# Codes and scales of each weight block in one DRAM row per partition, loaded by one transfer

### What does this kernel compute?

```python
def _mxfp4_matmul(x, codes, scales, block_size=32):
    w = codes * jnp.repeat(scales, block_size, axis=0)
    return x @ w

mod = (silu(c) @ wmod).reshape(16, 6, 1, -1)
sa, ca, ga, sb, cb, gb = ...                       # slices of mod; ga, gb kept at least 0.25 in size
h = layernorm(x) * (1 + ca) + sa                   # x: 16 x 256 x 256
q, k, v = (_mxfp4_matmul(h, ...) + b for q, k, v)  # 256 -> 16 heads of 128
attn = softmax(q @ k.T / sqrt(128))
x = x + ga * (_mxfp4_matmul(attn @ v, wo_codes, wo_scales) + bo)
h = layernorm(x) * (1 + cb) + sb
h = square(relu(h @ ternary(W_fc).T))              # 256 -> 1024
x = x + gb * (rms_norm(h) @ ternary(W_proj).T)
```

### Which lines change?

Codes and scales of a block are laid side by side in one array of 128 rows of 1024 values (512 codes, then 512 scales); the scale rows are repeated 32 times in DRAM ahead of the launch. A staging buffer is one tile twice as wide, at the same total size, and a block comes in one transfer of 512 KB in place of two of 256 KB. Products and splits read the halves of that tile.

```diff
--- before.py
+++ after.py
@@ -177,7 +177,7 @@
 SPLIT_JOBS = [sum(kind in "qkv" for kind, _ in JOBS[:j + 1]) for j in range(len(JOBS))]
 
 
-def build_adaln_block(nc, x, codes, scales, biases, bo, w_fc, w_proj, c_t, wmod, out):
+def build_adaln_block(nc, x, blocks, biases, bo, w_fc, w_proj, c_t, wmod, out):
 
 
 
@@ -226,8 +226,7 @@
         w2T = own("w2T", [P, HC, D], F32R)
         tern_region = [w1_at, top[0]]
         late_at = top[0]
-        w_stage = [own(f"w_stage{b}", [P, GW], F32) for b in range(NST)]
-        s_stage = [own(f"s_stage{b}", [P, GW], F32) for b in range(NST)]
+        w_stage = [own(f"w_stage{b}", [P, 2 * GW], F32) for b in range(NST)]
         tern = [own(f"tern{b}", [P, GW], F32) for b in range(2)]
         tern_abs = [own(f"tern_abs{b}", [P, GW], BF16) for b in range(2)]
         tern_sign = [own(f"tern_sign{b}", [P, GW], BF16) for b in range(2)]
@@ -373,9 +372,7 @@
             def load_block(i):
                 m, g = BLOCKS[i]
                 wait(sp, w_lo, i - NST + 1)
-                sp.dma_start(w_stage[i % NST][:, :], codes[m][g]).then_inc(w_in[i % NST], 16)
-                rows = scales[m][g].unsqueeze(1).to_broadcast([P // BLOCK, BLOCK, GW])
-                sp.dma_start(s_stage[i % NST][:, :], rows).then_inc(w_in[i % NST], 16)
+                sp.dma_start(w_stage[i % NST][:, :], blocks[m][g]).then_inc(w_in[i % NST], 16)
 
             def load_tern(k):
                 wait(sp, t_abs, 2 * (k - 1))
@@ -436,8 +433,9 @@
             def product(i):
 
                 b = i % NST
-                pool.wait_ge(w_in[b], 32 * (i // NST + 1))
-                pool.tensor_tensor(w_stage[b][:, :], w_stage[b][:, :], s_stage[b][:, :], ALU.mult).then_inc(w_prod, 1)
+                pool.wait_ge(w_in[b], 16 * (i // NST + 1))
+                pool.tensor_tensor(w_stage[b][:, 0:GW], w_stage[b][:, 0:GW], w_stage[b][:, GW:2 * GW],
+                                   ALU.mult).then_inc(w_prod, 1)
 
             for b in range(B):
                 pool.wait_ge(ln1_var, b + 1)
@@ -512,7 +510,7 @@
                         act.wait_ge(out_done, max(POS[h, b] for h in (h0, h1) for b in range(B)) + 1)
                     else:
                         act.wait_ge(job_ready, max(JOB_AT[m, h] for h in (h0, h1)) + 1)
-                act.activation(w[m][HI][g % NRING[m]][:, :], w_stage[i % NST][:, :], ACT.Copy,
+                act.activation(w[m][HI][g % NRING[m]][:, :], w_stage[i % NST][:, 0:GW], ACT.Copy,
                                scale=HD ** -0.5 if m == "q" else 1.0).then_inc(w_hi, 1)
 
             act.wait_ge(c_in, 16)
@@ -642,7 +640,7 @@
             def split_weights(i):
                 m, g = BLOCKS[i]
                 dve.wait_ge(w_hi, i + 1)
-                dve.scalar_tensor_tensor(w[m][LO][g % NRING[m]][:, :], w_stage[i % NST][:, :],
+                dve.scalar_tensor_tensor(w[m][LO][g % NRING[m]][:, :], w_stage[i % NST][:, 0:GW],
                                          HD ** -0.5 if m == "q" else 1.0, w[m][HI][g % NRING[m]][:, :].bitcast(F32),
                                          ALU.mult, ALU.subtract).then_inc(w_lo, 1)
 
@@ -660,8 +658,9 @@
             for b in range(B):
                 ln_apply(0, b, x_in, xn1, 0, ln1_rstd, xn1_ready)
 
-            dve.wait_ge(w_in[0], 32)
-            dve.tensor_tensor(w_stage[0][:, :], w_stage[0][:, :], s_stage[0][:, :], ALU.mult).then_inc(w_prod, 1)
+            dve.wait_ge(w_in[0], 16)
+            dve.tensor_tensor(w_stage[0][:, 0:GW], w_stage[0][:, 0:GW], w_stage[0][:, GW:2 * GW],
+                              ALU.mult).then_inc(w_prod, 1)
 
             dve.wait_ge(mod1_ps_ready, 1)
             ps = t_ps[:, 0:2 * DC * B].rearrange("p (k d b) -> p k d b", k=2, d=DC)
@@ -1019,13 +1018,18 @@
         return np.ascontiguousarray(array.reshape(shape).transpose(order))
 
 
+    def block_rows(codes, scales):
+
+        return np.concatenate([codes, np.repeat(scales, BLOCK, axis=1)], axis=2)
+
     shared = {}
     for m in "qkv":
-        shared[f"w{m}_codes"] = rows(a[f"w{m}_codes"], DC, P, G, VG * HD, order=(2, 1, 0, 3)).reshape(G, P, GW)
-        shared[f"w{m}_scales"] = rows(a[f"w{m}_scales"], DC, P // BLOCK, G, VG * HD,
-                                      order=(2, 1, 0, 3)).reshape(G, P // BLOCK, GW)
-    shared["wo_codes"] = rows(a["wo_codes"], G, VG, P, D, order=(0, 2, 1, 3)).reshape(G, P, GW)
-    shared["wo_scales"] = rows(a["wo_scales"], G, VG, P // BLOCK, D, order=(0, 2, 1, 3)).reshape(G, P // BLOCK, GW)
+        shared[f"w{m}_blocks"] = block_rows(
+            rows(a[f"w{m}_codes"], DC, P, G, VG * HD, order=(2, 1, 0, 3)).reshape(G, P, GW),
+            rows(a[f"w{m}_scales"], DC, P // BLOCK, G, VG * HD, order=(2, 1, 0, 3)).reshape(G, P // BLOCK, GW))
+    shared["wo_blocks"] = block_rows(
+        rows(a["wo_codes"], G, VG, P, D, order=(0, 2, 1, 3)).reshape(G, P, GW),
+        rows(a["wo_scales"], G, VG, P // BLOCK, D, order=(0, 2, 1, 3)).reshape(G, P // BLOCK, GW))
     shared["biases"] = np.concatenate([rows(a[f"b{m}"], H, HD, order=(1, 0)) for m in "qkv"], axis=1)
     shared["bo"] = np.ascontiguousarray(a["bo"].reshape(1, D))
     shared["w_fc"] = rows(a["W_fc"].T, DC, P, HID // GW, GW, order=(0, 2, 1, 3)).reshape(TP // 2, P, GW)
@@ -1042,7 +1046,7 @@
     ins = {name: nc.dram_tensor(name, value.shape, mybir.dt.from_np(value.dtype), kind="ExternalInput").ap()
            for name, value in maps[0].items()}
     out = nc.dram_tensor("out", (P, TC, D), F32, kind="ExternalOutput").ap()
-    build_adaln_block(nc, ins["x"], {m: ins[f"w{m}_codes"] for m in "qkvo"}, {m: ins[f"w{m}_scales"] for m in "qkvo"},
+    build_adaln_block(nc, ins["x"], {m: ins[f"w{m}_blocks"] for m in "qkvo"},
                       ins["biases"], ins["bo"], ins["w_fc"], ins["w_proj"], ins["c_t"], ins["wmod"], out)
     result = run_bass_kernel_spmd(nc, maps, core_ids=list(range(CORES)))
     per_core = [result.results[core]["out"].transpose(1, 0, 2).reshape(B, S, D) for core in range(CORES)]
```

### Where does the old version spend its time?

How to read it: one execution, slowest core, us unless ns; L and a number is a source line. 1 busy time by engine, 2 the same in 40 slices (tenths; PEclk the granted TensorE clock), 3 DMA queues, 4 the chain that set the end, 5 groups by cost and what they waited for, 6 DMA issues and landing times.

```text
span 236.9 us, 4035 instructions; the slowest of 8 cores (226.7 to 236.9 us)
## 1 busy us (share of the span) xinstructions
PE 204.4 (86%) x1341; PEld 183.5 (77%) x1341; DVE 163.8 (69%) x301; ACT 136.9 (58%) x327; POOL 117.4 (50%) x108
## 2 busy tenths in 40 slices
PE   8667897379776999999999995999699999995992
PEld 5546686347765998898998984898599999995982
DVE  2445468527949247989779895588946879869594
ACT  2053376435655417589577774685466777683870
POOL 3113444365165236589576639517934315227571
PEclk9875699958999659999999998899999999999795
DMA  5844784333845131524604843162000000000002
GB/s 101 235 163 133 211 250 144 129 126 67 186 156 164 76 133 53 138 87 126 166 14 59 199 149 132 42 144 101 25 3 0 0 3 1 4 0 0 0 3 89
DMA packets 11852, 22.57 MB, mean 95 GB/s; under 512 B 1204, under 2 KB 1718, under 8 KB 11832
## 3 DMA queue, kind: packets, MB, share of 16 engines
q1 hardware_dynamic: 11832, 22.32, 33.7%
HBM read 21.79 MB, written 0.53 MB: 94 GB/s over the span
## 4 chain that ended last, share of the span: by engine, by line
PE 35%; DMA 22%; DVE 15%; POOL 9%; issue 7%; SPq 5%; ACT 5%; DVEq 0%; POOLq 0%; ACTq 0%
DMA s_stage<-wq_scales 10%; DMA s_stage<-wk_scales 9%; PE y_ps L948 5%; PE s_ps L913 4%; PE o_ps L934 4%; PE t_ps L922 4%; PE a_ps L874 4%; DMA s_stage<-wv_scales 3%; SPq L376 3%; POOL w_stage L440 3%; PE b_ps L874 2%; POOL prob L453 2%; PE a_ps L886 2%; DVE wk_lo L645 2%; PE b_ps L886 2%
## 5 line engine op out<-in xcount | busy, mean ns | idle before, releaser
L440 POOL TENSOR_TENSOR w_stage<-w_stage,s_stage 128x512 f32<-128x512 f32 x31 | 42.0, 1359 | 55.4 <-DMA s_stage<-wk_scales 20.8
L453 POOL TENSOR_TENSOR prob<-prob,row_inv 128x512 f32<-128x512 f32 x32 | 35.7, 1121 | 33.6 <-DVE row_inv L742 33.6
L561 ACT ACTIVATE prob<-s_ps,neg_max 128x256 f32<-128x256 f32 x64 | 29.6, 470 | 14.7 <-PE t_ps L922 10.0
L922 PE MATMUL t_ps<-ident,prob 128*128 128x128 f32 x128 | 20.9, 289 | 17.1 <-POOL prob L453 16.5
L745 DVE TENSOR_TENSOR pT_lo<-t_ps,pT_hi 128x512 fp32r<-128x512 f32 x32 | 21.8, 682 | 15.9 <-ACT pT_hi L567 15.8
L567 ACT ACTIVATE pT_hi<-t_ps 128x512 fp32r<-128x512 f32 x32 | 19.1, 597 | 23.1 <-PE t_ps L922 23.1
L922 PEld LDWEIGHTS t_ps<-ident,prob 128*128 128x128 f32 x128 | 15.2, 146 | 20.7 <-POOL prob L453 18.3
L737 DVE TENSOR_REDUCE neg_max<-s_ps 128x2 f32<-128x512 f32 x32 | 21.7, 682 | 3.3 <-PE s_ps L913 3.3
L913 PE MATMUL s_ps<-kT_hi,qT_hi 128*128 128x256 f32 x64 | 20.2, 315 | 0.3 <-DVE kT_lo L694 0.3
L750 DVE SCALAR_TENSOR_TENSOR oT_lo<-o_ps,bias,oT_hi 128x256 fp32r<-128x256 f32 x32 | 15.2, 475 | 6.2 <-ACT oT_hi L572 6.1
L572 ACT ACTIVATE oT_hi<-o_ps,bias 128x256 fp32r<-128x256 f32 x32 | 15.2, 473 | 6.8 <-PE o_ps L934 6.0
(11 more groups left out here) (184 smaller groups left out, 571.1 us busy)
## 6 DMA issues: line engine op xcount, KB each, us to landing
w_stage<-wq_codes SPq DMA_DIRECT2D x8, 256.0 KB
s_stage<-wq_scales SPq DMA_DIRECT2D x8, 256.0 KB
w_stage<-wk_codes SPq DMA_DIRECT2D x8, 256.0 KB
s_stage<-wk_scales SPq DMA_DIRECT2D x8, 256.0 KB
w_stage<-wv_codes SPq DMA_DIRECT2D x8, 256.0 KB
s_stage<-wv_scales SPq DMA_DIRECT2D x8, 256.0 KB
w_stage<-wo_codes SPq DMA_DIRECT2D x8, 256.0 KB
s_stage<-wo_scales SPq DMA_DIRECT2D x8, 256.0 KB
```

Of the source, the lines that this page charges most:

```text
L440: pool.tensor_tensor(w_stage[b][:, :], w_stage[b][:, :], s_stage[b][:, :], ALU.mult).then_inc(w_prod, 1)
L453: pool.tensor_tensor(prob[:, n % 2, :, :], prob[:, n % 2, :, :], row_inv[:, n % 2, :].unsqueeze(2).to_broadcast([P, QC, S]), ALU.mult).the ...
L561: e = act.activation(prob[:, n % 2, q, :], s_ps[n % 2][:, q * S:(q + 1) * S], ACT.Exp, bias=neg_max[:, n % 2, q:q + 1], accum_out=row_sum[ ...
L922: mm = pe.transpose(t_ps[:, k * S + q * P:k * S + (q + 1) * P], prob[:, n % 2, q, k * P:(k + 1) * P], ident[:, :])
```

### What were the times without the change?

| what | value |
|---|---|
| time, median of 2 runs | 237.79 us (235.76 to 239.82) |
| profiled execution: its own time, and the span of its slowest core | 238.67 us, 236.9 us |
| spans of the 8 cores in it | 226.7 to 236.9 us |
| mean granted TensorE clock of the 8 cores | 0.911 to 0.951 |
| busy share PE, VectorE, ScalarE, GpSimd | 86%, 69%, 58%, 50% |
| chain that ended last: PE, DMA, VectorE, GpSimd | 35%, 22%, 15%, 9% |
| GpSimd's idle time ahead of the weight products (L440), x31 | 55.4 us, all ended by DMA of scales |
| PE's idle time ahead of transposes (L922), ended by GpSimd's normalising | 16.5 us in 7 waits |
| DMA: bytes, share of the 16 engines | 22.32 MB, 33.7% |

### What was predicted before the run?

Weight-block loading was taken as the bound where the change acts. Gains of 6, 5, 3.5 and 2 us sum to 16.5, less about 1 for new waits: 237.8 - 15.5 = about 222 us, range 214 to 231.

### What happened to the run time?

The edit saved 10.8% of the run time.

The kernel after takes 211.35 us (median of 11 runs, 210.63 to 211.9) against 237.05 us for the kernel before beside it (10 runs). The ratio is 0.892, with a 95% interval of 0.890 to 0.895, so it is faster by 25.7 us. Its profiled execution took 210.63 us, with cores from 205.8 to 208.8 us.

A forecast was written before the change was run, and what follows sets the result against it.

The forecast's parts named there:

- the two rates in the queue: Rows of the load queue: codes near 330 GB/s on all engines, scales at 95 to 105 GB/s on about four.
- The waits of the two early stretches: At 34:47 and 63:76: 6 us back of PE's 8.7 us idle, plus 5 us from the granted clock.
- The late part: Loading stretches between 128 and 162 us, estimated at a third of the earlier two, give 2 us.
- The time of a block: Loading of each weight block where the change acts: 1.9 us expected instead of 3.3 us.
- The start: One 12.8 us chain wait for scales behind queued blocks gives about 3.5 us; layer norm and modulation bind soon after.
- New waits behind the old ones: Waits coming up behind, on softmax and on GpSimd, take about 1 us from the gain.

### Why the direction was right and the size was missed

**The main cause** of the 25.7 us is that the scale transfers ran on four of the 16 DMA engines, because their source was a broadcast with an outer dimension of four rows. With plain scale rows, and still two transfers, the kernel took 212.57 us against 236.91 us for the one before: 24.3 us. Some 19 of these come already with a broadcast of 8 or 16 outer rows (217.77 and 217.59 us), in which rows are still read 16 and 8 times; the other 5 come only with plain rows. The trace follows the outer dimension: four rows gave two tenths of the engines and about 100 GB/s, eight gave five tenths and 181 to 199 GB/s, and with 16 and with 128 nine tenths and more were busy. The reverse test is as plain: one merged, plain 512 KB transfer with an outer dimension of four ran at about 100 GB/s and took the kernel to 280.17 us (one run). The Trainium skill, page "DMA: Bandwidth & Descriptors", section "Why a DMA increments its semaphore by 16 and not by 1", says that the engines used are the largest number up to 16 that divides the sizes of the slowest dimension (above size 1) of both access patterns; these runs, with 4, 8, 16 and 128, agree.

**The forecast** read this mechanism from the two rates in the queue, and it held. Forecast was 222 us with a range of 214 to 231; measured was 211.35 us, below the range. The step that failed is the size of the gain on the path: 11 us were entered for the early loading part, which gave 17.4, and 2 us for the late one, which gave 7.0. Between the slowest cores of the two traces that is 11.4 us of the 12.6 us by which the profiled gain of 28.1 us passed the 15.5 us of the sum. The terms of the sum one by one:

- **The waits of the two early stretches, the largest miss.** The forecast had found 8.7 us in which PE idled and 7.6 us that the low clock cost behind them. It entered 6 and 5 of these, and gave no reason for leaving out the other 5.3 us. Cut at equal work, the part from the first normalising of the softmax to that of unit 9 went from 43.8 + 17.1 = 60.9 us to 30.6 + 12.9 = 43.5 us: 17.4 us. PE's idle time within it fell from 12.0 to 1.5 us, so by 10.5 where 6 were entered, and its busy time from 48.9 to 42.0 us, so by 6.9 where 5 were entered. The granted clock of the two stretches of this part was 0.92 and 0.70 before, and 1.00 after; at these, 32.9 x 0.08 + 16.0 x 0.30 = 7.4 us is what the clock cost, an estimate that covers the 6.9. So nearly all of the idle time and of the clock loss came back. The 12.0 us also hold idle time outside the two stretches that had been looked at.
- **The late part, from 124 us on.** It was entered at 2 us, as a share of the earlier gain, without a row of its own. From there to the end, with 715 matmul records of PE in both traces, the kernel went from 112.5 to 105.5 us: 7.0 us. PE's idle time gave 3.9 us (12.4 to 8.5) and its busy time 3.1 us (100.1 to 97.0), while the granted clock rose from 0.95 to 0.99. Here too the low clock behind the waits had cost about as much as the waits.
- **The time of a block** was sized well. It was put at 1.9 us, from 285 GB/s with all engines busy. The kernel after moved its loads at 299 GB/s when all engines are counted busy, 1.75 us for a block, and a block alone in the queue took some 2 us. Only the best slices reached 382 to 437 GB/s.
- **The start**: 3.5 us forecast, 3.8 us found.
- **New waits behind the old ones**, 1 us forecast, do not show. The stretch of 31 us in the middle, already at the full clock before, kept its length to within 0.1 us.
- **The spread of the cores.** The forecast worked on the slowest core alone and did not ask why it was slowest. Before, the eight cores took 226.7 to 236.9 us, mean 230.4; after, 205.8 to 208.8 us, mean 207.5. The mean fell by 22.9 us, and the slowest core's distance from it from 6.5 to 1.3 us, which is another 5.2 us of the profiled 28.1.

A simpler reading of the page before would have come nearer: the chain held DMA for 22% of 236.9 us = 52 us. At 1.9 us for a block instead of 3.3 that is 52 x 1.4 / 3.3 = 22 us less, or 216 us, before any gain from the clock. That it comes near here is one case, and no rule.

**What merging adds.** One transfer in place of two, with plain rows in both, was ahead by 1.2 us in one comparison and by 1.8 us in another, with intervals that overlap. It is at most a small part of the gain.

**What stays open.** Sixteen outer rows, each read eight times, gave 217.59 us, 5.0 us more than plain rows, although all 16 engines were busy, and eight rows did as well as sixteen. Reading a row again and again does not by itself explain it. As a mean of the eight cores the packets took 82.1 us of full engines with sixteen rows and 77.0 to 78.4 us with plain ones, but 77.4 us with eight rows, each read 16 times, and 76.0 us in the kernel before, each read 32 times. What sixteen and eight rows each lose was not tried.

### What carries over to other kernels?

When the share of DMA engines in a slice sits at a simple fraction, a quarter or a half, look at the outer dimension of the transfer's source before touching its size or number: a broadcast of a few rows moves at the rate of a few engines, and repeating the rows in DRAM can be cheaper than repeating them in the transfer. When sizing such a gain, set beside each other PE's idle time and the chain's DMA share times the shortening of the transfer, and add the low clock behind each wait; PE's idle time alone came out too low here (12.0 us of 17.4 in the early part). Leave out a part of a loss that was found only with a reason that the trace shows, and read a row for every stretch that enters the sum. Ask also why the slowest core is the slowest, since a wait that drops the clock on some cores only is paid in full by the metric.

### What did the runs show of the hardware?

The clock in the same stretch differed from core to core. In the kernel before, from 76 to 94 us, core 2 and core 7 (length; busy us of PE, weight loads, VectorE, ScalarE and GpSimd, with their instructions; granted clock, DMA share, GB/s):

```profile
76.00:94.00 18.00, 17.34 (x124) 15.96 (x127) 14.01 (x24) 10.99 (x29) 10.12 (x8) 1.00 0.38 123
```

```profile
76.00:94.00 18.00, 18.00 (x99) 16.93 (x98) 9.85 (x18) 9.36 (x24) 7.94 (x7) 0.72 0.27 89
```

Core 2 kept 1.00 and ended at 226.7 us, core 7 had 0.72 and ended at 231.7 us. This stretch alone does not set the end: core 1 kept 1.00 in it too and ended at 234.7 us. PE is busy for all of core 7's 18 us and yet has fewer matmul records (99 against 124), so a full busy share hid the loss. With most of the waits gone, all cores stand between 0.962 and 0.982 of the full clock.

By an estimate from three kernels, each microsecond that a block took longer cost the kernel some 20 us. From about 2 us (a block alone, kernel after) to 3.3 us (before) the kernel lost 25.7 us. From 3.3 to 5.2 us (512 KB at 100 GB/s, one merged transfer with an outer dimension of four) it lost another 43 us, some 23 for each, with a mean granted clock of 0.851 to 0.873 (one run).
